# Attention scores by row strips of 32, with the maxima sent into a spare query row by DMA

## The diff under test

`diag`, `minus` and the shift tiles are gone. A head's scores now use only its own 32 rows, as a strip of rows of TensorE's array. A half is two strips (eight heads) of one sequence, in a pair of PSUM banks, one bank for each strip. Scores read 31 rows of the strip. The maxima of a sequence (16 for each query) are transposed by TensorE, copied by ScalarE with scale -1, and written by DMA into row 31 of every strip of `q_stack`, whose `k_stack` counterpart is filled with ones; the transposed scores read all 32 rows. Reductions and exponentials span 1024 columns, where they spanned 512. The fills of `k_stack`, `q_stack` and `v_pad` move from VectorE to GpSimd, whose `diag` fills go. The heads are laid out in another order in the weights (`_slots`), and every engine has a new order. Long stretches of the diff below, mostly of removed lines that the functions above show, are left out.

```diff
@@ -68,9 +68,9 @@
-LAG_T, LAG_V = 2, 2
-PO_QUADRANTS = 1
+HALVES = 2
+HEADS = NJ * NG
+MAX_ROW = SLOT - 1
...
-                s.k_diag, s.k_diag_po = sig(of + "k_diag", SEQS), sig(of + "k_diag_po", SEQS * PO_QUADRANTS)
-                s.shift = [sig(of + f"shift{i}", SEQS * NG // 2) for i in range(2)]
-                s.s_ps, s.max = sig(of + "s_ps", SEQS * NG), sig(of + "max", SEQS * NG)
-                s.t_ps, s.exp = sig(of + "t_ps", SEQS * NG), sig(of + "exp", SEQS * NG)
+                s.s_ps, s.max = sig(of + "s_ps", SEQS * HALVES), sig(of + "max", SEQS * HALVES)
+                s.maxT_ps, s.maxT = sig(of + "maxT_ps", SEQS), sig(of + "maxT", SEQS)
+                s.max_in = [sig(of + f"max_in{b}", 16) for b in range(SEQS)]
...
-                s.shift = parts[:].rearrange("p (i k) t -> p i (k t)", i=2).rearrange("p i (j n) -> p i j n", j=NJ)
-                s.diag = mine("diag", [128, SEQS, NG, NJ, N], f32r)
+                s.maxT = mine("maxT", [HEADS, SEQS, N], f32r)
...
+                s.pair = [ctx.enter_context(nc.psum_tensor(f"pair{g}_{i}", [128, 2, NG * N], f32)) for i in range(HALVES)]
+                at = [s.pair[i // 2][:, i % 2, :] for i in range(4)]
+                bank = [at[1], at[2], at[0], at[3]]
...
-            def score_bank(s, u):
-                return s.bank[(0, 2, 3)[2 * u % 3]]
-            def score_T_bank(s, u):
-                return s.bank[(0, 2, 3)[(2 * (u + LAG_T) + 1) % 3]]
+            def score_T_pair(s, b, hf):
+                return s.pair[0 if b == SEQS - 1 else hf]
             def heads(s, b):
-                to = s.bank[1][:, 2 * N * b:2 * N * (b + 1)]
+                to = s.pair[1][:, b, 0:2 * N]
...
+                for b in range(SEQS):
+                    sp.wait_ge(s.maxT.sem, s.maxT.at(b + 1))
+                    sp.dma_start(g.q_stack[MAX_ROW::SLOT, :, b * N:(b + 1) * N].bitcast(f32),
+                                 g.maxT[:, b, :].bitcast(f32)).then_inc(s.max_in[b].sem, 16)
+                    yield
...
+                def score(b, hf):
+                    if b == 0 and hf == 0:
+                        pe.wait_ge(s.k_in.sem, s.k_in.at(3 * 16))
                         pe.wait_ge(s.v_sb.sem, s.v_sb.at(1))
                         pe.wait_ge(s.q_in.sem, s.q_in.at(3 * 16))
+                    if b >= 1:
+                        pe.wait_ge(s.max.sem, s.max.at(HALVES * (b - 1) + hf + 1))
+                        if hf == 1:
+                            pe.wait_ge(s.maxT.sem, s.maxT.at(b))
+                    to = g.pair[hf]
                     if s.windowed:
+                        for i in range(2):
+                            mm(to[:, i, :], masks[:, 2 * NG * N:], masks[:, 0:NG * N], start=True, stop=True)
+                    for i in range(NG):
+                        for k in range(2):
+                            r = SLOT * (2 * hf + k)
+                            last = mm(to[:, k, i * N:(i + 1) * N], g.q_stack[r:r + MAX_ROW, i, b * N:(b + 1) * N],
+                                      g.k_stack[r:r + MAX_ROW, i, b * N:(b + 1) * N],
+                                      start=not s.windowed, stop=True, skip_group_check=True)
+                    last.then_inc(s.s_ps.sem, 1)
+                def maxima_T(b):
+                    pe.wait_ge(s.max.sem, s.max.at(HALVES * (b + 1)))
+                    nc.tensor.transpose(g.pair[1][0:HEADS, 0, 0:N], g.row_max[:, b, :], ident).then_inc(s.maxT_ps.sem, 1)
+                def score_T(b, hf):
+                    if hf == 0:
+                        pe.wait_ge(s.max_in[b].sem, s.max_in[b].at(16))
+                    if b == 0:
+                        pe.wait_ge(s.max.sem, s.max.at(HALVES + hf + 1))
+                        if hf == 1:
+                            pe.wait_ge(s.maxT.sem, s.maxT.at(SEQS))
+                    else:
+                        pe.wait_ge(s.exp.sem, s.exp.at(1 if hf == 0 else HALVES + 1))
+                    to = g.score_T_pair(b, hf)
                     if s.windowed:
+                        for i in range(2):
+                            mm(to[:, i, :], masks[:, 2 * NG * N:], masks[:, NG * N:2 * NG * N], start=True, stop=True)
+                    for i in range(NG):
+                        for k in range(2):
+                            r = SLOT * (2 * hf + k)
+                            last = mm(to[:, k, i * N:(i + 1) * N], g.k_stack[r:r + SLOT, i, b * N:(b + 1) * N],
+                                      g.q_stack[r:r + SLOT, i, b * N:(b + 1) * N],
+                                      start=not s.windowed, stop=True, skip_group_check=True)
+                    last.then_inc(s.t_ps.sem, 1)
+                def probs_v(b, hf):
+                    pe.wait_ge(s.exp.sem, s.exp.at(max(HALVES, HALVES * b + hf + 1)))
                     num, den = g.heads(b)
                     a = CONST["sum"][0]
+                    for j in (2 * hf, 2 * hf + 1):
+                        for i in range(NG):
+                            mm(den[SLOT * i:SLOT * (i + 1)], const[:, a + SLOT * j:a + SLOT * (j + 1)], g.probs[:, b, j, i, :],
+                               start=j == 0, stop=j == NJ - 1, skip_group_check=True)
+                        for i in range(NG):
+                            last = mm(num[SLOT * i:SLOT * (i + 1)], g.v_pad[:, b, NJ * i + j, :], g.probs[:, b, j, i, :],
+                                      start=False, stop=j == NJ - 1, skip_group_check=True)
+                    if hf == HALVES - 1:
                         last.then_inc(s.pv.sem, 1)
...
+                score(0, 0)
+                yield
+                score(0, 1)
+                yield
+                score(1, 0)
+                yield
+                maxima_T(0)
+                yield
+                score(1, 1)
+                yield
+                maxima_T(1)
+                yield
+                score_T(0, 0)
+                yield
+                score_T(0, 1)
+                yield
+                score_T(1, 0)
+                yield
+                probs_v(0, 0)
+                yield
+                probs_v(0, 1)
+                yield
+                score_T(1, 1)
+                yield
+                probs_v(1, 0)
+                yield
+                probs_v(1, 1)
+                yield
...
+                for b in range(SEQS):
+                    sc.wait_ge(s.maxT_ps.sem, s.maxT_ps.at(b + 1))
+                    act_fn(g.maxT[:, b, :], g.pair[1][0:HEADS, 0, 0:N], ACT.Copy, scale=-1.0).then_inc(s.maxT.sem, 1)
+                    yield
+                for b in range(SEQS):
+                    for hf in range(HALVES):
+                        sc.wait_ge(s.t_ps.sem, s.t_ps.at(HALVES * b + hf + 1))
+                        act_fn(g.probs[:, b, 2 * hf:2 * hf + 2].rearrange("p j g n -> p (j g n)"),
+                               g.score_T_pair(b, hf)[:].rearrange("p j n -> p (j n)"), ACT.Exp, scale=SCALE).then_inc(s.exp.sem, 1)
...
+            for g in groups:
+                po.memset(g.v_pad[:], 0.0).then_inc(pad_fills, 1)
+                po.memset(g.k_stack[:].bitcast(f32), 1.0).then_inc(pad_fills, 1)
+                po.memset(g.q_stack[:].bitcast(f32), 0.0).then_inc(pad_fills, 1)
...
+                def maximum(b, hf):
+                    u = HALVES * b + hf
                     dv.wait_ge(s.s_ps.sem, s.s_ps.at(u + 1))
-                    nc.vector.tensor_reduce(g.row_max[:, b, NJ * j:NJ * (j + 1)],
-                                            g.score_bank(u)[:].rearrange("p (j k) -> p j k", j=NJ), AX, ALU.max).then_inc(s.max.sem, 1)
+                    nc.vector.tensor_reduce(g.row_max[:, b, 2 * NG * hf:2 * NG * (hf + 1)],
+                                            g.pair[hf][:].rearrange("p j (g k) -> p (j g) k", g=NG), AX, ALU.max).then_inc(s.max.sem, 1)
...
-                for g in groups:
-                    nc.vector.memset(g.v_pad[:], 0.0).then_inc(pad_fills, 1)
-                    yield
-                    nc.vector.memset(g.k_stack[:].bitcast(f32), 0.0).then_inc(pad_fills, 1)
-                    yield
-                    nc.vector.memset(g.q_stack[:].bitcast(f32), 0.0).then_inc(pad_fills, 1)
-                    yield
...
-    return w.reshape(w.shape[0], NJ, NG, D).transpose(0, 1, 3, 2).reshape(w.shape[0], C)
+    return w.reshape(w.shape[0], NG, NJ, D).transpose(0, 2, 3, 1).reshape(w.shape[0], C)
```

More of the change, by code:

```diff
@@ L67 @@
 N_PIECES, RING = len(PIECE_COLS), 4
-LAG_T, LAG_V = 2, 2
-PO_QUADRANTS = 1
+HALVES = 2
+HEADS = NJ * NG
+MAX_ROW = SLOT - 1
 ORDERS = {
     "SP":
-        "22212120022222211002222222222221111000011110000",
+        "22222220022112222222002211222220011000000111100001100111111",
     "PE":
[L84 to L88, removed]
+        "0001011000100011101101110011000011010001000010011010111101100000110000001000000100010000001000100010"
+        "0011100010001100010001100000011000111000000100010000111110011101111110111111111011100101111111111111"
```

(111 more changed lines are left out.)

3 lines of the change are left out of this document (removed).

## The program it belongs to

```python
# B=32 sequences, N=128 tokens, C=128 channels, 16 heads x 8
q = (x @ Wq + bq).reshape(B, N, 16, 8).transpose(0, 2, 1, 3)
k = (ctx @ Wk + bk).reshape(B, N, 16, 8).transpose(0, 2, 1, 3)   # x in the windowed one
v = (ctx @ Wv + bv).reshape(B, N, 16, 8).transpose(0, 2, 1, 3)
attn = jnp.einsum('bhqd,bhkd->bhqk', q, k) * 8 ** -0.5           # last 64 keys in the windowed one
attn = softmax(attn, axis=-1)
out = jnp.einsum('bhqk,bhkd->bhqd', attn, v)
x = layernorm(x + out.transpose(0, 2, 1, 3).reshape(B, N, 128) @ Wo + bo)
```

## Where the time went without the edit

| | before |
|---|---|
| median of 3 executions | 263.73 us (259.56 to 265.98) |
| profiled execution, span of its slowest core | 258.7 us (cores 252.0 to 258.7); its own time is not among the figures |
| TensorE matmuls busy | 215.0 us, 83% (x1876) |
| TensorE weight loads busy | 174.1 us, 67% |
| VectorE busy | 199.3 us, 77% (x534) |
| ScalarE busy | 107.5 us, 42% (x295) |
| GpSimd busy | 81.3 us, 31% (x86) |
| chain that ended last, by engine | PE 55%, DVE 30%, issue 5%, DMA 4% |

### Profiler output for the unedited kernel

One profiled execution on the slowest core, in us unless ns is written; L12 is line 12 of the kernel. 1 busy time (PEld: TensorE's weight loads), 2 busy tenths in 40 slices (PEclk: granted clock), 3 DMA queues, 4 the chain that ended last, 5 costly groups with the idle time before them and its releaser, 6 DMA issues.

```text
span 258.7 us, 5095 instructions; the slowest of 8 cores (252.0 to 258.7 us)
## 1 busy us (share of the span) xinstructions
PE 215.0 (83%) x1876; PEld 174.1 (67%) x1876; DVE 199.3 (77%) x534; ACT 107.5 (42%) x295; POOL 81.3 (31%) x86
## 2 busy tenths in 40 slices
PE   0657853679999999999999789799899789979980
PEld 0337632447777889999989677477576467858870
DVE  0889368991447888898888997887998787898863
ACT  2455333177556224423324345455556456322000
POOL 0497759565544010000011213523536314010011
PEclk9995555555699999999999999999999999995555
DMA  6613733233690000000003000201102100000001
GB/s 125 193 56 75 164 80 120 61 76 71 142 285 10 3 0 1 3 0 3 0 1 104 21 3 17 105 3 63 62 3 86 39 3 1 3 0 1 0 3 41
DMA packets 11017, 13.10 MB, mean 51 GB/s; under 512 B 1648, under 2 KB 10608, under 8 KB 10864
## 3 DMA queue, kind: packets, MB, share of 16 engines
q1 hardware_dynamic: 10992, 12.77, 18.3%
HBM read 7.78 MB, written 0.26 MB: 31 GB/s over the span
## 4 chain that ended last, share of the span: by engine, by line
PE 55%; DVE 30%; issue 5%; DMA 4%; ACT 2%; SPq 1%; POOL 1%; DVEq 0%; POOLq 0%; ACTq 0%
PE bank L610 11%; DVE diag L950 9%; PE bank L397 6%; PE bank L518 5%; PE bank L401 5%; PE bank L398 5%; PE bank L535 4%; PE bank L503 4%; DVE row_max L956 4%; PE bank L523 3%; PE bank L538 3%; DMA plain<-in_plain 2%; DVE work L1083 2%; DVE x L1069 2%; DVE work L1078 2%
## 5 line engine op out<-in xcount | busy, mean ns | idle before, releaser
L722 ACT ACTIVATE work<-bank 128x256 f32<-128x256 f32 (+1 forms) x58 | 22.2, 384 | 57.8 <-PE bank L401 57.7
L610 PE MATMUL bank<-plain,work 128*128 128x128 f32 (+2 forms) x264 | 43.5, 310 | 3.3 <-DVE x L1069 2.5
L692 ACT ACTIVATE parts<-const,row_max 128x128 fp32r<-128x128 f32 x96 | 30.8, 392 | 35.3 <-DVE row_max L956 22.1
L956 DVE TENSOR_REDUCE row_max<-bank 128x4 f32<-128x512 f32 x48 | 32.1, 684 | 16.8 <-PE bank L503 16.5
L397 PE MATMUL bank<-xT_hi,w_lo 128*128 128x256 f32 (+1 forms) x124 | 41.5, 334 | 2.0 <-DVE work L1083 1.5
L809 POOL TENSOR_TENSOR parts<-const,row_max 128x512 fp32r<-128x512 f32 x24 | 25.9, 1080 | 51.6 <-PE bank L523 28.0
L610 PEld LDWEIGHTS bank<-plain,work 128*128 128x128 f32 (+2 forms) x264 | 37.5, 216 | 5.7 <-DVE work L1083 3.3
L758 POOL TENSOR_TENSOR rstd<-var,half 128x2 f32<-128x2 f32 x12 | 8.3, 690 | 90.4 <-DVE var L863 90.4
L401 PE MATMUL bank<-xT_lo,w_hi 128*128 128x256 f32 (+1 forms) x124 | 36.2, 292 | 0.0
L398 PE MATMUL bank<-xT_hi,w_hi 128*128 128x256 f32 (+1 forms) x124 | 36.1, 291 | 0.0
L518 PEld LDWEIGHTS bank<-q_stack,diag 128*128 128x128 f32 x192 | 31.3, 212 | 5.6 <-DVE row_max L956 2.4
(11 more groups left out here) (134 smaller groups left out, 333.9 us busy)
## 6 DMA issues: line engine op xcount, KB each, us to landing
ring<-in_split SPq DMA_DIRECT2D x16, 176.0 KB, 3.5
k_stack<-parts SPq DMA_DIRECT2D x18, 128.0 KB, 2.1
q_stack<-parts SPq DMA_DIRECT2D x18, 128.0 KB, 2.1
plain<-in_plain SPq DMA_DIRECT2D x1, 2120.0 KB, 11.4
ring<-in_split SPq DMA_DIRECT2D x4, 160.0 KB, 3.4
plain<-in_plain SPq DMA_DIRECT2D x2, 192.0 KB, 5.5
ring<-in_split SPq DMA_DIRECT2D x3, 128.0 KB, 2.1
const<-in_const SPq DMA_DIRECT2D x1, 324.0 KB, 3.8
```

Of the source, the lines that this page charges most:

```text
L610: last = mm(g.DOWN[e % 2][:, b * C:(b + 1) * C], g.hidden[r0:r0 + rows, v % 2, b * N:(b + 1) * N], W(wname)[r0:r0 + rows, col:col + C], st ...
L692: last = act_fn(g.shift[:, 0, i, :], ident, ACT.Copy, scale=g.row_max[:, b, NJ * j + i:NJ * j + i + 1])
L956: nc.vector.tensor_reduce(g.row_max[:, b, NJ * j:NJ * (j + 1)], g.score_bank(u)[:].rearrange("p (j k) -> p j k", j=NJ), AX, ALU.max).then_ ...
```

## Timing with the edit

New time over old: 1.015, so slower.

The changed kernel took 263.1 us (median of 4, 262.6 to 263.6) and the kernel before 261.6 us (median of 4, 259.1 to 266.0). The ratio is 1.015, with a 95% interval of 1.011 to 1.018; in some executions, whatever the kernel, the cores of one die show a lower clock and take longer, and the ratios here leave these out while the medians do not, so the two can differ. The profiled execution took 262.6 us and its slowest core spans 260.5 us.

The account below looks back on a forecast made before the run. TensorE was taken to be close to its limit, with VectorE's copies on the chain of waits. Savings of 4, 23 and some 7 us, less about 10 us, made 24 us off 263.7: 240 us, range 224 to 257.

Parts of the forecast that it names:

- VectorE's copies on the chain: Diagonal copies on VectorE, with 9% of the span on the chain of waits, go: 23 us saved.
- the shift matmuls: Shift work of 18 us on TensorE goes; some 7 us of it on the chain counted as saved.
- The named way to the other side: TensorE idles, later stages fall to half clock, 30 us of work takes twice as long: about 270 us; slower had chance 0.11.
- Round trips: A transpose, ScalarE copy and DMA per sequence, plus work replacing what leaves the chain: about 10 us added.
- The claim that pairs of strips overlap: Scores and transposed scores on TensorE, 192 small matmuls each: 56 us one behind another, falling towards 28 if pairs overlap.
- The fills: Six fills of up to 0.91 us leave VectorE, saving some 4 us at the start.

## Afterwards

### Why the prediction was wrong

The prediction was 240 us, 24 us faster. The kernel became 1.5% slower instead (ratio 1.015, interval 1.011 to 1.018; 263.1 us).

**Main cause.** With score matmuls of 31 and 32 rows, TensorE stayed at 1.2 GHz for long stretches although it was busy. On the slowest core the time at that clock rose from 77 to 125 us; 48 us more are worth up to 24 us, an estimate, which is as much as the gain that was expected. With every set of 8 such matmuls replaced by 4 matmuls of 128 rows, which at full clock take the same 0.58 us, the kernel took 243.0 us. The same kernel with its strips, and like that run with PSUM filled with zeros and nothing subtracted, took 263.6 us. With 4 matmuls of 64 rows it took 261.3 us, and with 4 of 32 rows 262.0 us. So neither the number of matmuls nor the overlap of strips decides, but that the matmuls use a part of the rows. Whether it is their height itself, or the changes between them and full-height matmuls that come with it, was not separated. A few of the 20 us, some 5 us at most, are not clock: in the windowed stage, full-height mask matmuls followed by row strips took 1.13 us for a half, and 0.84 us when both were full height.

**The step that failed.** The sum counted 23 us for VectorE's copies on the chain and 7 us for the shift matmuls, which both go, as if TensorE would go on at the clock that the old rows show, full from about 72 to 233 us. It has no term for a clock that answers to the new matmuls. In the stretch from 170 to 180 us TensorE was 10.0 of 10 us busy before, at full clock, and 9.1 of 10 us after, at half. What the removal of the copies gave is therefore visible early (the second group of sequences was 11 us ahead at the end of the first cross attention) and given back later (1.4 us behind at the end of the second).

**The named way to the other side** was that round trips leave TensorE idle, its clock falls, and 270 us result. Its outcome (the clock falls in later stages) came, its cause did not. With TensorE no longer waiting for the DMA of the maxima the kernel took 256.9 us, and the time at half clock stayed at 120 us. An idle stretch did precede the fall near 160 us; what the runs changed is how long the low clock then lasted.

**Round trips.** Together with the work that takes the place of the removed lines on the chain, they were put at 10 us. Removing the wait for the DMA gave 6.2 us with strips and 6.3 us with full-height matmuls. That term was of the right order, but one event accounts for as much: in the first attention stage TensorE was released only 9.0 us after an 8 KB DMA of maxima had been issued behind weight loads, and it stood idle for 6.2 us of them. That the weight loads held it up was not tested.

**TensorE's work.** The claim that pairs of strips overlap, so that 384 small matmuls need about 28 us, was right at full clock: 8 of them took 0.59 us, 74 ns each. At half clock 8 took 1.05 us, and the records of all 384 add up to 38.7 us. TensorE's work did fall: busy time times granted clock, summed over slices of 1 us on the slowest core, is 187 us before and 161 us after (an estimate). Its busy time fell by only 5 us, from 215.0 to 210.2 us, because more of it ran at half clock. The Trainium skill, "TensorE: Matmul & The Clock Gate", Part 3, says that tiles in different row groups run at the same time, and this trace agrees for two strips.

**The fills.** 4 us were expected at the start; the linear attention of the first group closed at 31.0 us instead of 36.8 us and that of the second at 35.3 instead of 37.8 us, so the term held.

With both costs taken away (full-height matmuls, no wait for the maxima) the kernel took 236.6 us. Half the score columns are left out in that run and the maximum is not subtracted, but the reductions and the exponentials are occupied as long as in the changed kernel, and TensorE has nearly the same work. That is 25.0 us under the 261.6 us of the kernel before, close to the 24 us forecast, and the two costs together took 26.5 us. As that run leaves work out, it is a bound on the gain with these orders and not a time that the design could reach.

**Open.** What starts a fall was not tested. The fall near 160 us comes after a stretch with TensorE 1.5 of 4 us busy (160 to 164 us); before the change, 2.2 of 4 us busy (164 to 168 us) brought none on the slowest core. The kernel with full-height matmuls still had a mean clock of 0.82, less than the 0.87 of the kernel before (mean of the cores), with one stretch at half clock between about 188 and 201 us; whether its gaps or its order explain that wasn't tried. Nor is it known how few strips suffice: in the second cross attention of the changed kernel TensorE was busy without a break from 207 to 223 us at half clock, and only four sets of 8 strips, 4 us in all, were among its work; all the rest had 128 rows. Whether these few strips held the clock down, or the changes of height around them, is open.

### What to carry to other kernels

When a change makes matmuls shorter in rows, ask what clock TensorE will have, not only how long it is occupied: strips that overlapped in pairs were worth less than full-height matmuls that occupy it equally long at full clock. Look at the granted clock beside the busy share of the same stretch; "busy 9.1 of 10, clock 0.50" is an engine that limits the kernel at half speed, and a busy time alone hides it. Look at what is issued ahead of a small DMA that others wait for; here 8 KB behind bulk loads took 9.0 us to land, and the kernel was 6 us faster once nothing waited for such DMAs.

### What was not expected of the hardware

- Matmuls of 32 and of 64 rows were alike for the clock (262.0 and 261.3 us, cores at 0.77 to 0.79 in the mean with 32 rows, slowest core at 0.764 with 64), and both unlike 128 rows (243.0 us, 0.825). I had expected 64 to lie between.
- Once low, the clock stayed low through some 20 us of nearly uninterrupted work in the kernel with strips (about 163 to 187 us on the slowest core: in slices of 4 us the clock is 0.89 from 160 to 164, 0.50 from 164 to 184, 0.62 from 184 to 188), and was full again from 170 us in the run with full-height matmuls. Here is a second such stretch of the kernel with strips, in its second cross attention (columns: us, busy us of PE, PEld, DVE, ACT and POOL, clock, DMA share, GB/s):

```profile
207.00:211.00 4.00, 4.00 (x23) 3.48 (x22) 2.79 (x10) 0.87 (x3) 0.00 (x0) 0.50 0.00 0
211.00:215.00 4.00, 4.00 (x22) 3.66 (x21) 1.07 (x6) 2.68 (x4) 0.00 (x0) 0.50 0.03 6
215.00:219.00 4.00, 4.00 (x60) 3.46 (x62) 1.65 (x10) 1.05 (x2) 0.00 (x0) 0.50 0.00 0
219.00:223.00 4.00, 4.00 (x53) 3.18 (x47) 2.28 (x6) 1.03 (x1) 0.00 (x0) 0.50 0.00 0
```

- Column-tiled matmuls with 128 rows and 32 output columns kept the full clock once it was there: of the 257 matmul records between 187 and 200 us, 192 are of that kind, and the clock stood at its full level. They did not bring it back by themselves: from 181.7 to 185.2 us TensorE ran nothing else, and the clock stayed at half throughout. The slice of 190 to 200 us after the change:

```profile
190.00:200.00 10.00, 8.92 (x179) 7.41 (x178) 6.79 (x21) 5.13 (x8) 0.69 (x1) 1.00 0.21 70
```

- Full-height mask matmuls ahead of row strips cost 0.3 us more for a pair of banks than ahead of full-height scores (1.13 against 0.84 us).
